# Order of the weight-fold matmuls in a LoRA plus int8 feed-forward kernel: folds in pairs at odd tiles

### Which function is being tuned?

```python
# cond: gated LoRA layer
out  = einsum('btc,oc->bto', x, W_base) + b_base
h    = einsum('btc,erc->bter', x, As)
lhs  = out + 2.0 * einsum('bter,eor,be->bto', h, Bs, cond_8)
# ffn: rows of lhs and columns of rhs scaled to int8
lhs_scale = max(|lhs| over channels) / 127
rhs_scale = max(|rhs| over rows) / 127
acc = int8(round(lhs / lhs_scale)) @ int8(round(rhs / rhs_scale))
return x + acc * lhs_scale * rhs_scale
```

### What does the change do?

The fold of chunk 0 for batch 1 stays at the very start. After that, no fold is issued at even tiles. At tile 1 the folds of chunks 1 and 2 of batch b+1 are issued in a row, ahead of the tile's product. At tile 3 the fold of chunk 3 of batch b+1 is followed by the fold of chunk 0 of batch b+2 (not in the last pair), also ahead of the tile's product; the waits for `a_hi` and `a_lo` of batch b+2 go there, from tile 0 of the next batch. The products of tiles 1 and 2, and of tile 3 and the next batch's tile 0, follow each other directly. The int8 products, the other engines' lists and all arithmetic are as before.

```diff
                     for t in range(NT):
                         j = NT * b + t
                         n = NT * s + t
-                        if folds and t == 0:
-                            wait(pe, a_hi_set, b + 1)
-                            wait(pe, a_lo_set, b + 1)
                         if first and n == 0:
+                            pe.wait_ge(a_hi_set, 1)
+                            pe.wait_ge(a_lo_set, 1)
                             pe.wait_ge(b_lo_set, 1)
-                        if folds:
-                            fold(NT * b + NT + t, 1 - s, t)
+                            fold(NT, 1, 0)
+                        if folds and t == 1:
+                            fold(j + NT, 1 - s, 1)
+                            fold(j + NT + 1, 1 - s, 2)
+                        if folds and t == 3:
+                            fold(j + NT, 1 - s, 3)
+                            if not last:
+                                wait(pe, a_hi_set, b + 2)
+                                wait(pe, a_lo_set, b + 2)
+                                fold(j + NT + 1, s, 0)
                         if not (first and n == 0):
                             product(j, b, s, t, first and s == 0)
```

### Where does the old version spend its time?

One profiled execution on the slowest core, in us unless ns is written; L12 is line 12 of the kernel. 1 busy time (PEld: TensorE's weight loads), 2 busy tenths in 40 slices (PEclk: granted clock), 3 DMA queues, 4 the chain that ended last, 5 costly groups with the idle time before them and its releaser, 6 DMA issues.

```text
span 298.4 us, 4447 instructions
## 1 busy us (share of the span) xinstructions
PE 286.1 (96%) x1230; PEld 204.5 (69%) x1246; DVE 250.6 (84%) x480; ACT 158.3 (53%) x274; POOL 180.8 (61%) x149
## 2 busy tenths in 40 slices
PE   6989999999999999999999999999999999999991
PEld 2457577777777777777777777777777777777750
DVE  1698899889889888988989889898888888888675
ACT  3428565565556456655655565466546545554330
POOL 2434558566665866576576757656675765666343
PEclk9999999999999999999999999999999999999999
DMA  6995152675959657494966759495765849446485
GB/s 162 354 415 178 38 176 73 209 231 148 312 127 260 226 195 221 155 297 134 261 214 220 202 197 278 113 290 177 246 197 192 261 123 322 138 123 209 86 270 211
DMA packets 47081, 61.47 MB, mean 206 GB/s; under 512 B 35168, under 2 KB 37472, under 8 KB 43104
## 3 DMA queue, kind: packets, MB, share of 16 engines
q1 hardware_dynamic: 47072, 61.36, 67.2%
HBM read 36.45 MB, written 16.78 MB: 178 GB/s over the span
## 4 chain that ended last, share of the span: by engine, by line
PE 76%; DVE 15%; issue 3%; DMA 3%; ACT 1%; DVEq 0%; SPq 0%
PE z_ps L304 16%; PE y_ps L281 15%; PE y_ps L284 15%; PE y_ps L278 15%; PE w_ps L251 4%; PE w_ps L253 4%; PE w_ps L252 4%; DVE y_max L517 3%; DVE y_ps L515 3%; PE w_ps L244 2%; DMA q_t<-q_int 2%; DVE z L530 2%; DMA b_raw<-lora_b_dram 2%; DVE w_ps L505 1%; DVE w_lo L509 1%
## 5 line engine op out<-in xcount | busy, mean ns | idle before, releaser
L633 POOL TENSOR_TENSOR xt_lo<-xt,xt_hi 128x512 fp32r<-128x512 f32 x60 | 77.3, 1290 | 88.2 <-ACT xt_hi L407 84.1
L412 ACT ACTIVATE q<-y_ps,y_inv 128x512 f32<-128x512 f32 x64 | 44.1, 689 | 106.9 <-DVE y_inv L523 106.9
L278 PE MATMUL y_ps<-w_hi,xt_hi 128*128 128x512 f32 x252 | 98.6, 391 | 0.0
L281 PE MATMUL y_ps<-w_lo,xt_hi 128*128 128x512 f32 x252 | 98.5, 391 | 0.0
L284 PE MATMUL y_ps<-w_hi,xt_lo 128*128 128x512 f32 x252 | 98.4, 390 | 0.0
L642 POOL TENSOR_TENSOR out_sb<-z,x_res 128x512 f32<-128x512 f32 x61 | 78.5, 1288 | 8.8 <-DVE z L530 8.8
L515 DVE TENSOR_TENSOR y_ps<-y_ps,bias_all 128x512 f32<-128x512 f32 x64 | 44.4, 694 | 18.3 <-PE y_ps L284 18.3
L304 PE MATMUL z_ps<-f_q,q_t 128*128 128x512 bf16 x228 | 54.6, 380 | 1.3 <-DVE z L530 0.2
L278 PEld LDWEIGHTS y_ps<-w_hi,xt_hi 128*128 128x128 f32 x252 | 47.3, 188 | 10.9 <-ACT q L412 0.2
L281 PEld LDWEIGHTS y_ps<-w_lo,xt_hi 128*128 128x128 f32 x252 | 47.3, 188 | 10.8 <-DVE w_lo L509 0.3
L284 PEld LDWEIGHTS y_ps<-w_hi,xt_lo 128*128 128x128 f32 x252 | 47.3, 188 | 10.2 <-POOL xt_lo L633 0.3
(11 more groups left out here) (58 smaller groups left out, 157.4 us busy)
## 6 DMA issues: line engine op xcount, KB each, us to landing
x_res<-x_in_dram SPq DMA_DIRECT2D x16, 1024.0 KB, 6.5
xt<-x_t_dram SPq DMA_DIRECT2D x15, 1024.0 KB, 5.2
out_dram<-out_sb SPq DMA_DIRECT2D x30, 512.0 KB, 3.4
w_base<-w_base_t_dram SPq DMA_DIRECT2D x4, 256.0 KB, 5.5
xt<-x_t_dram SPq DMA_DIRECT2D x4, 256.0 KB, 6.4
f_raw<-ffn_w_t_dram SPq DMA_DIRECT2D x4, 256.0 KB, 6.7
q_t<-q_int SPq DMA_TRANSPOSE x62, 2.6
out_dram<-out_sb SPq DMA_DIRECT2D x3, 256.0 KB, 2.6
```

The source lines that it names most:

```text
L278: nc.tensor.matmul(ps[:], hi, w_hi[:, s, k], start=(k == 0), stop=False)
L281: nc.tensor.matmul(ps[:], hi, w_lo[:, s, k], start=False, stop=False)
L412: nc.scalar.activation(q[:, t % 2], y_ps[t % 2][:], ACT.Copy, bias=MAGIC + Q_OFF, scale=y_inv[:, n:n + 1]).then_inc(q_set, 1)
L633: nc.gpsimd.tensor_tensor(xt_lo[:, s, k], xt[:, s, k], xt_hi[:, s, k].bitcast(fp32), ALU.subtract).then_inc(xt_lo_set, 1)
```

### What were the times without the change?

| | |
|---|---|
| median of 3 runs | 298.39 us (298.29 to 299.07) |
| the profiled execution's own time | 300.1 us |
| its span | 298.4 us |
| granted clock, mean | 0.998 of full speed |
| TensorE matmuls (PE) | 286.1 us busy, 96% |
| TensorE weight loads (PEld) | 204.5 us busy, 69% |
| VectorE (DVE) | 250.6 us busy, 84% |
| ScalarE (ACT) | 158.3 us busy, 53% |
| GpSimd (POOL) | 180.8 us busy, 61% |

### What happened to the run time?

Run time went up by 14.8%.

The changed kernel takes 342.81 us (342.18 to 344.8, 6 runs) against 298.38 us (298.19 to 299.07, 6 runs): 1.148 times the time, 95% interval 1.145 to 1.151. That is slower, as forecast, but 44.4 us slower instead of 28.6, and outside the range of 320 to 331 us.

A forecast was written before the change was run, and what follows sets the result against it. The prediction took TensorE, busy 96% of the span, to bound the kernel, so that waits add to the time: 298.4 + 26 (waits for `a_lo`) + 2.5 (start) = 327 us, between 320 and 331.

The forecast's parts named there:

- The wait: At tile 3, TensorE stands for `a_lo` before the moved fold: 2.0 us per batch, 26 us over batches 1 to 13.
- No gain from pairs: In TensorE's order, a product directly behind a product saves nothing, because a fold between them ran at the same step.
- The start: At the start, chunk 2's fold waits until 21.25 for chunk 0's `w_lo`, tile 1's product behind it; some 2.5 us stays.

### Why the direction was right and the size wrong

**Main cause.** The change moves the fold of chunk 0 of batch b+2 from the next batch's tile 0 to tile 3, and there its `a_lo` isn't ready: TensorE, which was busy 96% of the span, stands still once per batch, and behind eight of the 13 waits it goes on at half clock. With GpSimd making `a_lo` ahead of tile 2's `xt_lo`, and TensorE's new order untouched, the kernel took 301.8 us instead of 342.8, so this one wait and what follows it are 41 of the 44.4 us.

**The wait: right, in place and size.** The prediction followed `a_lo` back to the end of tile 1's product (row maximum, quantizing, `xt_hi`, `xt_lo`, `a_lo`: 7.14 us from the product's last matmul), set 5.4 us of TensorE work beside it, added 0.3 us for the semaphore and the weight load, and so forecast 2.0 us per batch and 26 us in 13 batches. The trace has 2.0 us per batch and 26.4 us; in one batch read there the chain took 7.11 us, and the fold began 0.24 us after the end of `a_lo`. With the fold of chunk 2 put back at tile 2, so that tile 1's product ends 0.69 us earlier against the moved fold, the wait shrank to 1.3 us per batch.

**No gain from pairs: right.** The prediction gave nothing for products directly behind products, as a fold between them ran at the same step. With the wait out of the way, 26 steps from one pair of int8 products to the next took 224.45 us against 224.34 before the change.

**What failed: TensorE was taken to go on at its old speed behind the wait.** The sum had one term for the waits and none for the clock. In eight of the 13 batches the granted clock falls to 0.50, the lower of TensorE's two levels (1.2 instead of 2.4 GHz), 0.4 to 1.6 us after the end of the wait, and the matmul step goes from 0.23 to 0.43 us for some 3 us. Each such stretch costs 1.6 us (12.27 against 10.67 us for that half of a batch), together 12.8 us. That the idle time is the reason was shown by filling it: with eight matmuls in each wait, whose results nothing reads, the waits were as long, the clock stayed at 1.00 from 50 to 250 us, and the kernel took 330.5 us, 12.3 less. The forecast of 327 us is close to that kernel, in which little but the waits is lost.

The Trainium skill, in "TensorE: Matmul & The Clock Gate", section "What's actually happening", says that a clock gate is set by how busy TensorE has been lately and has two states, 1.2 and 2.4 GHz. The trace agrees, with stretches at 0.50 and 1.00 only and steps of 0.43 and 0.23 us. The section "HAM oscillation — how this bites in real kernels" of the same page of the Trainium skill tells of a loop whose wait in each round sets the clock back each time; here a wait of 2.0 us did so in eight rounds of 13.

**The start: near in number, partly by luck.** The prediction had 2.5 us there, since the fold of chunk 2 is held up until the `w_lo` of chunk 0 is done, and tile 1's product now stands behind it. With only the `a_lo` wait removed, 2.8 us over the kernel before remained (ratio 1.008, 1.005 to 1.011). The wait was there, 4.4 us for that `w_lo`, but so was half clock behind it: 13 steps of 0.43 us instead of 0.23, about 2.6 us, which the prediction put at nothing here too. The two together are more than 2.8 us, so something else made up for part of them. In that trace TensorE reached the fold of chunk 0 at 12.95 us, in that of the kernel before at 15.38 us, with the same instructions ahead of it, so the two traces don't split the 2.8 us further. With the folds of batch 0 in their old order as well the clock was full there, and the kernel was another 1.25 us faster, still 1.004 times the time before (1.000 to 1.008); where that last part comes from stays open.

**The sum.** Waits 26.4, half clock in the batches 12.8, start 2.8: 42.0 us of 44.4. The remaining 2.4 us aren't assigned. At batch 0 the moved fold adds one more idle piece of 0.95 us, and the 2.8 us were measured against a median of 298.98 us for the kernel before, the 44.4 us against one of 298.38.

### What carries over to other kernels?

When a consumer moves ahead in one engine's list, go to the producer's list, follow its chain back to the last event of the bound engine, and compare the two lengths; here that gave a wait of 2.0 us, as measured. Then price the wait on TensorE with the clock as well: a wait of 2 us per batch cost 3 us on average, and swapping two operations on an engine that was 61% busy took both away. Where a wait can't be removed, matmuls without use in it may pay, as they did here (342.8 to 330.5 us).

### What did the runs show of the hardware that was not expected?

Idle pieces of 1.8 us (2.0 us of lost time; 1.6 us in the first) in an otherwise full TensorE stream were followed by half clock in eight of 13 batches and by full clock in five, with the same instructions ahead of them; what decides between them no run shows. Idle pieces of 1.1 us at the same place were followed by half clock in none of 12 batches, and the four idle pieces of 3.2 to 4.5 us at the start of four kernels were each followed by it.
